# Turning the gated unit's weights at the start of a four-block graph kernel, and loading them turned later

## The chip, the cores and the metric

The kernel runs on one core of a Trainium2 chip. The metric is the device time of one execution in microseconds. TensorE (PE), VectorE (DVE), ScalarE (ACT), GpSimd (POOL) and SyncE (SP) run their own instruction streams and meet at semaphores; transfers are issued on the queues of SP, POOL and ACT and share 16 DMA engines.

## The reference

3125 nodes with 256 features, 50000 edges sorted by target, 16 relations. Four residual blocks follow each other:

```python
x = x + sage(layernorm(x), W_self, W_neigh, bias, src, dst)      # three layers, mean over in-neighbours
x = x + experts(layernorm(x), 8 experts, two per node, gelu)
x = x + gated(layernorm(x), relvectors, w_ih, w_hh, b_ih, b_hh, src, dst, edge_type)
x = x + experts(layernorm(x), 16 experts, two per node, relu)

def gated(h, ...):
    msg = h[src] + relvectors[rel]
    red = segment_sum(msg, dst)
    gi, gh = red @ w_ih.T + b_ih, h @ w_hh.T + b_hh               # w_ih, w_hh: 768 x 256
    r, z = sigmoid(gi[0] + gh[0]), sigmoid(gi[1] + gh[1])
    n = tanh(gi[2] + r * gh[2])
    return (1 - z) * n + z * h
```

## The kernel before

Nodes are cut into 25 tiles of 128 rows. The stages stand one after the other, each in a block that ends in a barrier of all engines.

**build_counts** (L180) makes a table `counts` of 25 x 3200 half-precision numbers on each partition: how many edges go from one node to another. Its memory serves as scratch until the numbers are written. SP loads `dst` and `src` (L261, L262); VectorE packs target, relation and source of an edge into one word (L342 to L347); SP stores the packed edges (L266) and goes on with the five loads of the first layer's weights (`load_layer`, L268). TensorE turns the packed words (L540) and counts edges ahead of each window of five targets (L546); VectorE makes block numbers of these (L358). POOL gathers the blocks (`fetch_rows`, L295), VectorE compares them (L363) and finds where each window begins (L372), and POOL gathers the windows' edges (`fetch_edges`, L299): blocks 0 to 2, then the first edges, then blocks 3 and 4, then edges 1 to 4. TensorE turns the first edges (`turn`, L552), VectorE unpacks them into keys (L384 to L404), and 53 steps run (`step`): VectorE makes one-hot tables (L413), TensorE multiplies them into six banks (L560, L567), ScalarE writes the banks to `counts` (L622). Ahead of the steps TensorE has nothing between L546 and L552. SP waits for all gathers of edges (L270) and then copies `x` into a padded buffer (L271).

**run_layers** and the first experts (`route`, `run_experts`) follow.

**relate** (L1540) mixes the chosen experts' outputs into `x` tile by tile (L1716, L1723), normalizes, and splits each tile into two half-precision parts. TensorE multiplies the parts of all 25 tiles by the counts: tiles 0 to 7 together while the parts come (L1630), the other 17 one after the other in two banks (L1649). VectorE takes a finished sum out of its bank (`keep_sums`, L1750, L1752) into one of two buffers `out`, once the store before has freed it; SP stores it (L1599). A bank is free for the next tile after L1752. On SP's queue the two loads of the gated unit's weights (`load_gru_rows`, L1605 and L1898, 768 KB each) stand between the last normalized tile and the first sum. They land in `w_rows`, 12 KB on each partition.

**gru** (L1901) is the gated unit. SP issues three loads for each of the first tiles (sums, states, source: L1971 to L1973), the two biases after the second tile (L1976). TensorE first turns the weights: 24 transposes of 128 x 128 (L1995) over four banks, which ScalarE (L2070) and VectorE (L2124) copy by turns into `wT`. Then, for each tile, it turns the next tile's sums and states (`turn`, L2005), waits for ScalarE's copy (L2074), and multiplies by `wT` (L2017, L2021); VectorE and ScalarE make gates and candidate of it, from `pre` (L2146) on.

The second experts (`route`, `run_experts`) and `combine` end the kernel. The order of the work is the written order of each engine's instructions; there is no planner.

Of the kernel before, what the change touches and what calls it, by code (L numbers as in the profile page):

```python
# [23 lines left out]
P = 128  # L24
N_NODES = 3125
D = 256
# [153 lines left out]
def build_counts(nc, ins, cst, dr):  # L180
    with ExitStack() as ctx:
# [15 lines left out]
        edges = late[:, 14:14 + WG, NP // 2 - P:NP // 2]  # L197

# [39 lines left out]
        degree_ready, slow_finished = sem("degree_ready"), sem("slow_finished")  # L238
        known = "the table is made on the chip"
        LIMITS = (NBLOCK, NP // SLOW_N, NT // SLOW_S)  # L240
        ALL_MOVED = BANKS * (STEPS + 2)

# [14 lines left out]
        with nc.Block() as block:  # L257

            @block.sync
            def _(sp):  # L260
# [273 lines left out]
            def _(pe):  # L534
# [79 lines left out]
            def _(act):  # L614
                act.dma_start(raw[:, 2], ins["edge_type_16"].rearrange("(p e) -> p e", p=EROWS)).then_inc(edge_loaded, 16)
                nc.scalar.preload_act_table(ACT.Copy)
                act.sem_inc(moved, BANKS * 2)
# [7 lines left out]
                steps(act, step, 0, STEPS - 1)  # L625
# [914 lines left out]
def relate(nc, ins, cst, dr, plan, parts, w_rows):  # L1540
# [3 lines left out]
    with ExitStack() as ctx:  # L1544
# [31 lines left out]
        with nc.Block() as block:  # L1576

            @block.sync
            def _(sp):
# [25 lines left out]
                load_gru_rows(sp, ins, cst, w_rows)  # L1605
# [289 lines left out]
def load_gru_rows(sp, ins, cst, w_rows):  # L1895

    for i, n in enumerate(("L1_gnn_w_ih", "L1_gnn_w_hh")):
        sp.dma_start(w_rows[:, i], ins[n].rearrange("(g p) d -> p g d", p=P)).then_inc(cst.gru_rows_loaded, 16)  # L1898


def gru(nc, ins, cst, dr, w_rows, sums, states, source, result, stats, E, router, router_bias, beta, tokens, logit, choice):  # L1901
# [3 lines left out]
    GC = G // P  # L1905
    with ExitStack() as ctx:
# [4 lines left out]
        wT = sb("wT", [P, 2, KD, G])  # L1911
# [17 lines left out]
        b_loaded, w_turned = sem("b_loaded"), sem("w_turned")  # L1929
        w_ready = [sem(f"w_ready{b}") for b in range(2)]  # L1930
        w_banks = [a[:].rearrange("p i c d -> p (i c d)") for a in ps_t] + [a[:] for a in ps_g]

        def chunk(n):

            i, g = n // GC, n % GC
            return wT[:, i, :, g * P:(g + 1) * P], w_banks[n % len(w_banks)][:, 0:D].rearrange("p (c d) -> p c d", c=KD)

# [20 lines left out]
        with nc.Block() as block:  # L1958
# [28 lines left out]
            def _(pe):  # L1987
                pe.wait_ge(cst.gru_rows_loaded, 32)

                for n in range(2 * GC):  # L1990
                    i, g = n // GC, n % GC
# [74 lines left out]
            def _(act):  # L2066
                nc.scalar.preload_act_table(ACT.Sigmoid)
                for n in range(0, 2 * GC, 2):
                    act.wait_ge(w_turned, n + 1)
                    nc.scalar.copy(*chunk(n)).then_inc(w_ready[0], 1)  # L2070
# [50 lines left out]
            def _(dve):  # L2121
                for n in range(1, 2 * GC, 2):
                    dve.wait_ge(w_turned, n + 1)
                    nc.vector.tensor_copy(*chunk(n)).then_inc(w_ready[1], 1)  # L2124
# [86 lines left out]
def four_blocks(nc, ins, out):  # L2211
# [4 lines left out]
    dr.own, dr.hn, dr.red = scratch("own", NP), scratch("hn", NP), scratch("red", NP)  # L2216
    dr.packed = nc.dram_tensor("packed", [N_EDGES + 2 * P, 1], I32, kind="Internal").ap()
# [84 lines left out]
```

## Time and profile before

| | before |
|---|---|
| median of 3 runs | 1658.71 us (1658.2 to 1660.55) |
| the profiled execution, its own time | 1659.02 us |
| its span, first to last instruction | 1657.3 us |
| TensorE busy, share | 1489.1 us, 90% |
| VectorE busy, share | 842.8 us, 51% |
| ScalarE busy, share | 512.6 us, 31% |
| GpSimd busy, share | 342.6 us, 21% |
| mean granted TensorE clock | 0.927 |
| bytes moved by DMA | 158.07 MB, 95 GB/s |

The shares are means over stages with different limits: in the counts VectorE and TensorE are both always busy, at the start neither is. What one place is worth is read from that place's timeline. The granted clock is 1.00 at 2.4 GHz and 0.50 at 1.2 GHz; it changes between the two many times in the span. A row that ends in [2.13 <-DVE ...] says how long its engine had idled before it and what ended that.

### The profile page before, as it was taken

How to read it: one execution, taken by the hardware profiler on the slowest of the kernel's cores; microseconds unless marked ns; L12 is line 12 of the kernel's file. 1: busy time of each engine (PE TensorE's matmuls, PEld its weight loads, DVE VectorE, ACT ScalarE, POOL GpSimd, SP SyncE). 2: the span in 40 equal slices, each digit the busy share in tenths (PEclk: the TensorE clock that was granted, in tenths of full speed). 3: DMA queues.
4: the chain of work that ended last, by engine and by line, in shares of the span. 5: the costliest groups of instructions: out<-in, count | busy, mean ns of one | idle time of the engine just before them, and what ended most of it. 6: DMA issues, size and time to landing. Idle time of an engine off the chain costs nothing. (4 is left out here: it accounts for less than half of the span.)

```text
span 1657.3 us, 33214 instructions
## 1 busy us (share of the span) xinstructions
PE 1489.1 (90%) x8652; PEld 1053.1 (64%) x8652; DVE 842.8 (51%) x2413; ACT 512.6 (31%) x1331; POOL 342.6 (21%) x393
## 2 busy tenths in 40 slices
PE   4795999999999999994999976899999849999977
PEld 3684754458444855553999962344666639999975
DVE  6996842233233357786233326511688872333327
ACT  2574410013000311111455446300223314555444
POOL 5000210013000310002555540000001224555530
PEclk9855999999999999995999998999999859999989
DMA  4000321124112332222223329500322245332436
GB/s 121 9 0 13 100 89 51 51 82 131 51 44 63 121 100 85 79 83 99 90 97 121 122 83 269 172 22 32 102 67 67 88 171 165 121 122 95 149 98 190
DMA packets 133645, 158.07 MB, mean 95 GB/s; under 512 B 16065, under 2 KB 118834, under 8 KB 133266
## 3 DMA queue, kind: packets, MB, share of 16 engines
q1 hardware_dynamic: 121810, 125.57, 24.4%
q0 software_dynamic: 11680, 31.61, 6.2%
q8 instruction: 25, 0.41, 0.1%
q14 instruction: 34, 0.28, 0.1%
q10 hardware_dynamic: 96, 0.20, 0.0%
HBM read 102.59 MB, written 57.93 MB: 97 GB/s over the span
## 5 line engine op out<-in xcount | busy, mean ns | idle before, releaser
L922 PE MATMUL layer_ps<-parts,counts 128*128 128x512 f16 x1875 | 409.1, 379 | 1.2 <-issue 0.6
L922 PEld LDWEIGHTS layer_ps<-parts,counts 128*128 (+1 forms) x1875 | 183.3, 98 | 217.7 <-issue 2.7
L1495 ACT ACTIVATE experts_hT<-experts_ps_h,experts_b_col 128x128 f32<-128x128 f32 x456 | 167.6, 368 | 205.4 <-PE experts_ps_h L1470 179.0
L1478 PE MATMUL experts_ps_y<-experts_rows,experts_hT 128*128 128x256 f32 x688 | 163.2, 380 | 0.1
L1416 POOL DMA_INDIRECT experts_fetched<-tokens,experts_index x116 | 112.1, 966 | 174.1 <-DVE experts_row L1524 139.5
L823 POOL TENSOR_TENSOR parts<-layer_rest,gru_rows 128x256 f32 (+2 forms) x75 | 54.5, 726 | 391.6 <-DVE layer_rest L798 391.6
L1519 DVE COPY experts_xT<-experts_ps_x 128x256 f32<-128x256 f32 x114 | 48.4, 425 | 168.0 <-PE experts_ps_x L1459 167.9
L1478 PEld LDWEIGHTS experts_ps_y<-experts_rows,experts_hT 128*128 128x128 f32 x688 | 124.3, 191 | 13.8 <-ACT experts_hT L1495 0.4
L984 DVE COPY layer_total<-layer_ps 128x256 f32<-128x256 f32 x75 | 31.9, 425 | 183.0 <-PE layer_ps L922 180.1
L1423 POOL DMA_INDIRECT chosen<-experts_y,experts_row x116 | 114.7, 989 | 43.5 <-issue 36.2
L1470 PEld LDWEIGHTS experts_ps_h<-experts_xT,experts_rows 128*128 128x128 f32 x976 | 120.1, 194 | 4.0 <-DVE experts_xT L1512 0.9
L754 ACT COPY layer_hT<-layer_ps_t 128x256 f32<-128x256 f32 x75 | 27.7, 369 | 305.2 <-PE layer_ps_t L721 304.6
L1470 PE MATMUL experts_ps_h<-experts_xT,experts_rows 128*128 128x128 f32 x976 | 120.6, 277 | 0.5 <-DVE experts_xT L1512 0.5
L1470 PEld LDWEIGHTS experts_ps_h<-experts_xT,gru_rows 128*128 128x128 f32 x848 | 104.5, 194 | 3.8 <-DVE experts_xT L1512 0.9
L1470 PE MATMUL experts_ps_h<-experts_xT,gru_rows 128*128 128x128 f32 x848 | 105.2, 278 | 0.5 <-DVE experts_xT L1512 0.5
L622 ACT CAST counts<-ps_counts 128x500 f32 (+1 forms) x159 | 81.3, 584 | 63.1 <-PE ps_counts L567 63.1
L560 PE MATMUL ps_counts<-is_place,is_row 128*128 128x125 f16 x636 | 82.5, 295 | 18.4 <-DVE is_place L413 17.3
L1649 PE MATMUL relate_ps<-parts_rel,counts 128*128 128x512 f16 x425 | 93.7, 384 | 2.1 <-DVE relate_out L1752 2.1
L2017 PE MATMUL gru_ps_g<-gru_wT,gru_xT 128*128 128x512 f32 x200 | 90.2, 593 | 0.2 <-ACT gru_xT L2074 0.2
L560 PEld LDWEIGHTS ps_counts<-is_place,is_row 128*128 128x128 f16 x636 | 68.2, 126 | 20.0 <-issue 17.7
L1526 DVE TENSOR_TENSOR experts_y<-experts_ps_y,experts_b_all 128x256 f32 x114 | 48.4, 425 | 59.1 <-PE experts_ps_y L1478 59.1
L742 PE MATMUL layer_ps_n<-gru_rows,layer_hT 128*128 128x256 f32 x300 | 78.1, 383 | 0.0
(323 smaller groups left out, 2050.8 us busy)
## 6 DMA issues: line engine op xcount, KB each, us to landing
experts_rows<-in_L_ffn_w SPq DMA_DIRECT2D x32, 512.0 KB, 5.4
gru_rows<-x SPq DMA_DIRECT2D x75, 128.0 KB, 2.2
own<-layer_own SPq DMA_DIRECT2D x75, 128.0 KB, 1.7
layer_own_in<-own SPq DMA_DIRECT2D x75, 128.0 KB, 2.1
h<-layer_out SPq DMA_DIRECT2D x50, 128.0 KB, 1.7
gru_rows<-h SPq DMA_DIRECT2D x50, 128.0 KB, 2.1
gru_rows<-chosen SPq DMA_DIRECT2D x25, 256.0 KB, 4.0
combine_y<-chosen SPq DMA_DIRECT2D x25, 256.0 KB, 3.7
```

Source lines behind the costliest of these rows:

```text
L560: last = nc.tensor.matmul(bank[:, j * PLACES:(j + 1) * PLACES], is_row[b][:, a, :, j], is_place[b][:, a, :, j], start=j == 0, stop=False, ...
L622: nc.scalar.copy(cst.counts[:, :, bass.ds((it * BANKS + a) * SUB * WIN, SUB * WIN)].rearrange("p s (j n) -> p s j n", j=SUB), ps[b * BANKS ...
L742: last = nc.tensor.matmul(ps[b][:, 0:D], hT[b][:, c, :], weights[:, c, lo:lo + D], start=c == 0, stop=c == KD - 1)
L823: nc.gpsimd.tensor_tensor(parts[live, bass.ds(t, 1), D:2 * D].rearrange("p a d -> p (a d)"), rest[b][live, :], cst.lo_scale[live, :], ALU. ...
L922: last = nc.tensor.matmul(ps[b][:], cst.counts[:, s, bass.ds(t * P, P)], parts[:, s, :], start=s == 0, stop=s == NT - 1)
L1416: pool.indirect_dma_start(fetched[:, b, :], None, dr.tokens, bass.IndirectOffsetOnAxis(ap=index[:, b:b + 1], axis=0)).then_inc(fetch_done[ ...
L1423: pool.indirect_dma_start(dr.chosen, bass.IndirectOffsetOnAxis(ap=row[:, b:b + 1], axis=0), y[:, b, :], None).then_inc(y_stored[b], 16)
L1470: last = nc.tensor.matmul(ps_h[c][:, 0:P], up[b][:, i, c * P:(c + 1) * P], xT[:, i, :], start=i == 0, stop=i == KD - 1)
L1478: last = nc.tensor.matmul(ps_y[:, 0:D], hT[:, c, :], down[b][:, c, :], start=c == 0, stop=c == KH - 1)
L1495: nc.scalar.activation(hT[:, c, :], ps_h[c][:, 0:P], function, bias=b1_col[:, bass.ds(e * KH + c, 1)]).then_inc(hT_ready, 1)
L1649: last = nc.tensor.matmul(ps[bank][:], cst.counts[:, s, bass.ds(t * P, P)], parts[:, s, :], start=s == 0, stop=s == NT - 1)
L2017: nc.tensor.matmul(ps_g[d][:], xT[d][:, i, c, :], wT[:, i, c, 0:2 * D], start=i == 0 and c == 0, stop=i == 1 and c == KD - 1)
```

## The change

The weights of the gated unit are loaded, turned and stored at the start of `build_counts`. SP issues four loads of 384 rows each (pieces of 1 KB) into unused columns of `counts`, ahead of the layer's loads. TensorE turns them, 24 transposes over the six banks of the counts, between the counting of edges and the transpose of the first edges; ScalarE alone copies them to another place in `counts`. SP then waits for these twelve copies and stores the turned weights to a buffer `gru_wT`, 12 KB to a row. TensorE waits for the copies before the first step, and ScalarE waits for the store before step 16, which overwrites the place. In `relate` the two loads now read the turned weights, 6 KB to each partition, at the same place of SP's queue; in `gru` the transposes, their copies and the buffer `wT` are gone, and the products read `w_rows`.

```diff
@@ build_counts, SP
                 sp.wait_ge(zeroed, 1)
+                for i, n in enumerate(("L1_gnn_w_ih", "L1_gnn_w_hh")):
+                    for g in range(2):
+                        half = i * 2 + g
+                        sp.dma_start(w_home(half), ins[n][g * 3 * P:(g + 1) * 3 * P, :].rearrange("(c p) d -> p c d", p=P).bitcast(
+                            I32)).then_inc(w_loaded, 16)
                 load_layer(sp, ins, cst, 0)
+                sp.wait_ge(w_kept, 4 * 3)
+                sp.dma_start(dr.gru_wT.rearrange("p (s g) -> p s g", s=2 * KD), w_after.bitcast(F32)).then_inc(w_stored, 16)
                 for g in range(WG):
                     sp.wait_ge(edges_loaded[g], 16)
...
                 sp.wait_ge(filled, 16 * 2)
+                sp.wait_ge(w_stored, 16)
@@ build_counts, TensorE
+                pe.wait_ge(w_loaded, 16 * 4)
+                for n in range(4 * 3):
+                    rows_of, bank, _ = w_chunk(n)
+                    if n >= len(ps):
+                        pe.wait_ge(w_kept, n - len(ps) + 1)
+                    for c in range(KD):
+                        last = nc.tensor.transpose(bank[:, c * P:(c + 1) * P], rows_of[:, c * P:(c + 1) * P], cst.ident[:])
+                    last.then_inc(w_turned, 1)
                 pe.wait_ge(tiles_kept, 1)
                 turn(0, 0).then_inc(edges_turned, 1)
+                pe.wait_ge(w_kept, 4 * 3)
                 steps(pe, step, 0, 4)
@@ build_counts, ScalarE
+                for n in range(4 * 3):
+                    _, bank, turned_rows = w_chunk(n)
+                    act.wait_ge(w_turned, n + 1)
+                    nc.scalar.copy(turned_rows, bank.rearrange("p (c d) -> p c d", c=KD)).then_inc(w_kept, 1)
                 act.sem_inc(moved, BANKS * 2)
...
-                steps(act, step, 0, STEPS - 1)
+                steps(act, step, 0, 16)
+                act.wait_ge(w_stored, 16)
+                steps(act, step, 16, STEPS - 1)
@@ relate, SP
-                load_gru_rows(sp, ins, cst, w_rows)
+                load_gru_weights(sp, cst, dr, w_rows)
@@
-def load_gru_rows(sp, ins, cst, w_rows):
-
-    for i, n in enumerate(("L1_gnn_w_ih", "L1_gnn_w_hh")):
-        sp.dma_start(w_rows[:, i], ins[n].rearrange("(g p) d -> p g d", p=P)).then_inc(cst.gru_rows_loaded, 16)
+def load_gru_weights(sp, cst, dr, w_rows):
+
+    for i in range(2):
+        sp.dma_start(w_rows[:, i].rearrange("p c d -> p (c d)"), dr.gru_wT[:, i * 6 * D:(i + 1) * 6 * D]).then_inc(
+            cst.gru_weights_loaded, 16)
@@ gru
-        wT = sb("wT", [P, 2, KD, G])
+        wT = w_rows[:].rearrange("p i c d -> p i (c d)").rearrange("p i (k g) -> p i k g", k=KD)
@@ gru, TensorE
-                pe.wait_ge(cst.gru_rows_loaded, 32)
-
-                for n in range(2 * GC):
-                    i, g = n // GC, n % GC
-                    if n >= len(w_banks):
-                        pe.wait_ge(w_ready[n % 2], (n - len(w_banks)) // 2 + 1)
-                    for c in range(KD):
-                        last = nc.tensor.transpose(w_banks[n % len(w_banks)][:, c * P:(c + 1) * P],
-                                                   w_rows[:, i, g, c * P:(c + 1) * P], cst.ident[:])
-                    last.then_inc(w_turned, 1)
-                for done in w_ready:
-                    pe.wait_ge(done, GC)
+                pe.wait_ge(cst.gru_weights_loaded, 32)
```

The copies of the transposes on ScalarE and VectorE in `gru` (L2068 to L2070, L2122 to L2124) go as well.

On TensorE, at the start of `build_counts`, the rows stood so (`ps_edges` holds the turned edges, `ps_small` the counts of edges, `ps_counts` the banks of the steps):

```order
L540 MATMUL ps_edges<-ident,counts 125x80 x5
L546 MATMUL ps_small<-ones,counts 128x1 x25
L552 MATMUL ps_edges<-ident,counts 128x128
L245 UNCONDITIONAL_BRANCH
L245 ISA
L558 ISA
L560 MATMUL ps_counts<-is_place,is_row 128x125 x4
```

With the change:

```order
L560 MATMUL ps_edges<-ident,counts 125x80 x5
L566 MATMUL ps_small<-ones,counts 128x1 x25
L597 MATMUL ps_counts<-ident,counts 128x128 x24
L572 MATMUL ps_edges<-ident,counts 128x128
L257 UNCONDITIONAL_BRANCH
L257 ISA
L578 ISA
L580 MATMUL ps_counts<-is_place,is_row 128x125 x4
```

The 24 transposes of the weights (L597) now stand ahead of the transpose of the first edges (L572).

On SP, from the store of the packed edges to the copy of `x`, with the change:

```order
L278 DMA packed<-counts 80x625
L283 DMA counts<-in_L_gnn_w_ih 128x3x256 x2
L283 DMA counts<-in_L_gnn_w_hh 128x3x256 x2
L702 DMA gru_rows<-in_L_gnn_W_self 128x256
L703 DMA gru_rows<-in_L_gnn_W_neigh 128x256
L702 DMA gru_rows<-in_L_gnn_W_self 128x256
L703 DMA gru_rows<-in_L_gnn_W_neigh 128x256
L704 DMA gru_rows<-in_L_gnn_bias 128x256
L287 DMA gru_wT<-counts 512x1x768
L290 DMA x<-in_x 64x12500
```

The four loads of weights (L283) and the store of the turned ones (L287) are new; the other rows stood in this order before (L266, L667 to L669, L271).

On TensorE, at the start of `gru`, the rows stood so (`gru_rows` is `w_rows`, `gru_x_0` and `gru_x_1` a tile's sums and states):

```order
L1995 MATMUL gru_ps_t<-ident,gru_rows 128x128 x4
L1995 MATMUL gru_ps_g<-ident,gru_rows 128x128 x4
L1995 MATMUL gru_ps_t<-ident,gru_rows 128x128 x4
L1995 MATMUL gru_ps_g<-ident,gru_rows 128x128 x4
L1995 MATMUL gru_ps_t<-ident,gru_rows 128x128 x4
L1995 MATMUL gru_ps_g<-ident,gru_rows 128x128 x4
L2005 MATMUL gru_ps_t<-ident,gru_x_0 128x128 x2
L2005 MATMUL gru_ps_t<-ident,gru_x_1 128x128 x2
```

With the change:

```order
L2021 MATMUL gru_ps_t<-ident,gru_x_0 128x128 x2
L2021 MATMUL gru_ps_t<-ident,gru_x_1 128x128 x2
L2021 MATMUL gru_ps_t<-ident,gru_x_0 128x128 x2
L2021 MATMUL gru_ps_t<-ident,gru_x_1 128x128 x2
L2033 MATMUL gru_ps_g<-gru_rows,gru_xT 128x512 x4
L2037 MATMUL gru_ps_n<-gru_rows,gru_xT 128x256 x4
```

The first two tiles' transposes (L2005 before, L2021 now) are the first work, and the product (L2033) comes behind both.

## Rows read from the trace of the kernel before

**Rows 1.** Timeline, 7 to 27 us: start, us, engine, line, work, [idle before <-releaser].

```profile
7.02 0.32 SPq L266 DMA_DIRECT2D packed<-counts  x1
...
7.38 0.42 SPq L667 DMA_DIRECT2D gru_rows<-in_L_gnn_W_self  x1
...
11.30 1.13 POOL L295 DMA_INDIRECT counts<-packed,block_i  x1 [6.41 <-DVE block_i L358]
...
15.35 0.95 POOL L299 DMA_INDIRECT counts<-packed,begin_i  x1 [0.40 <-DVE begin_i L372]
...
17.96 0.45 PE L552 MATMUL ps_edges<-ident,counts 128*128 128x128 f32 x1 [7.77 <-DMA counts<-packed,begin_i]
...
26.39 0.87 PE L560 MATMUL ps_counts<-is_place,is_row 128*128 128x125 f16 x6 [7.98 <-DVE is_place L413]
```

**Rows 2.** Windows: stretch, length, busy us by engine, PEclk, DMA share, GB/s.

```profile
90.00:120.00 30.00, 30.00 (x364) 26.46 (x364) 30.00 (x62) 23.17 (x46) 0.00 (x0) 0.50 0.00 0
```

**Rows 3.** Line L1898, loads of the weights: ns min/median/max, starts; landing.

```profile
L1898 SPq DMA_DIRECT2D gru_rows<-in_L_gnn_w_ih x1: 438/438/438, 1053.6 to 1053.6; - x1
L1898 SPq DMA_DIRECT2D gru_rows<-in_L_gnn_w_hh x1: 620/620/620, 1054.1 to 1054.1; - x1
...
DMA to landing us min/median/max: 5.3/6.1/6.9
```

**Rows 4.** Line L1995, the weights' transposes: ns min/median/max, first and last start.

```profile
L1995 PE MATMUL gru_ps_t<-ident,gru_rows x12: 418/418/445, 1158.0 to 1162.1; 128*128 128x128 f32 x12
...
L1995 PE MATMUL gru_ps_g<-ident,gru_rows x12: 418/418/418, 1158.9 to 1163.0; 128*128 128x128 f32 x12
```

**Rows 5.** Line L2005, the tiles' transposes, same columns.

```profile
L2005 PE MATMUL gru_ps_t<-ident,gru_x x100: 272/273/302, 1163.9 to 1301.3; 128*128 128x128 f32 x100
```

**Rows 6.** Line L1416, the experts' gathers of rows, time to landing.

```profile
DMA to landing us min/median/max: 2.7/2.8/5.3
```

**Rows 7.** DMA issues, 781 to 784 us: KB, us to landing.

```profile
experts_b_all<-in_L_ffn_b SPq DMA_DIRECT2D x1, 1024.0 KB, 4.9
```

**Rows 8.** Timeline of VectorE, within 1053 to 1082 us.

```profile
1062.42 0.42 DVE L1750 COPY relate_mixed<-relate_ps 128x256 f32<-128x256 f32 x1 [3.34 <-DMA red<-relate_out]
```

**Rows 9.** Timeline of TensorE, 1054 to 1078 us.

```profile
1058.63 10.96 PE L1649 MATMUL relate_ps<-parts_rel,counts 128*128 128x512 f16 x50
1071.71 6.60 PE L1649 MATMUL relate_ps<-parts_rel,counts 128*128 128x512 f16 x22 [2.13 <-DVE relate_out L1752]
```

**Rows 10.** Line L1599, the stores of sums, time to landing.

```profile
DMA to landing us min/median/max: 1.7/1.7/4.1
```

**Rows 11.** Windows around the stall in the sums.

```profile
1068.30:1071.72 3.42, 1.29 (x7) 0.41 (x5) 2.21 (x7) 0.00 (x0) 0.00 (x0) 1.00 0.23 77
1071.72:1075.13 3.41, 3.41 (x9) 1.28 (x10) 0.61 (x2) 0.00 (x0) 0.00 (x0) 0.50 0.23 77
```

**Rows 12.** Timeline, every engine, 1148 to 1176 us.

```profile
1157.99 0.35 SPq L1971 DMA_DIRECT2D gru_x<-red  x1
...
1158.86 0.42 SPq L1973 DMA_DIRECT2D gru_before<-x  x1
...
1159.28 0.37 ACT L2070 COPY gru_wT<-gru_ps_t 128x256 f32<-128x256 f32 x1
...
1163.94 1.07 PE L2005 MATMUL gru_ps_t<-ident,gru_x 128*128 128x128 f32 x8 [0.56 <-ACT gru_wT L2070]
...
1165.24 3.70 PE L2017 MATMUL gru_ps_g<-gru_wT,gru_xT 128*128 128x512 f32 x8 [0.24 <-ACT gru_xT L2074]
...
1170.71 0.69 DVE L2146 TENSOR_TENSOR gru_pre<-gru_ps_g,gru_both 128x512 f32<-128x512 f32 x1 [1.93 <-PE gru_ps_n L2021]
```

**Rows 13.** Line L1973 within 1157 to 1163 us, time to landing.

```profile
DMA to landing us min/median/max: 2.1/3.3/6.5
```

**Rows 14.** Windows, start and middle of the gated unit.

```profile
1157.06:1163.88 6.82, 5.35 (x24) 4.84 (x24) 2.55 (x6) 3.44 (x7) 0.59 (x1) 0.50 0.56 172
1175.00:1250.00 75.00, 75.00 (x272) 46.25 (x272) 60.74 (x171) 22.72 (x42) 0.00 (x0) 1.00 0.23 69
```

More of the change, by code:

```diff
@@ L197, in build_counts @@
         edges = late[:, 14:14 + WG, NP // 2 - P:NP // 2]
+        w_after = late[:, 19:19 + 2 * KD, BANK:BANK + 3 * D]
         base = sb("base", [P, NWIN])
@@ L238, in build_counts @@
         degree_ready, slow_finished = sem("degree_ready"), sem("slow_finished")
+        w_loaded, w_turned, w_kept, w_stored = sem("w_loaded"), sem("w_turned"), sem("w_kept"), sem("w_stored")
         known = "the table is made on the chip"
@@ L241, in build_counts, with w_home, w_chunk @@
         ALL_MOVED = BANKS * (STEPS + 2)
+        def w_home(half):
+            return late[:, 5 + half, BANK:BANK + 3 * D].rearrange("p (c d) -> p c d", d=D)
+        def w_chunk(n):
+            i, g = n // (3 * KD), n % (3 * KD)
+            return (w_home(n // 3)[:, n % 3, :].bitcast(F32), ps[n % len(ps)][:, 0:D],
+                    late[:, 19 + i * KD:19 + (i + 1) * KD, BANK + g * P:BANK + (g + 1) * P].bitcast(F32))
         def steps(engine, step, first, last):
@@ L1889, in _ @@
                 last_of(u, use, b)
-def load_gru_rows(sp, ins, cst, w_rows):
-    for i, n in enumerate(("L1_gnn_w_ih", "L1_gnn_w_hh")):
-        sp.dma_start(w_rows[:, i], ins[n].rearrange("(g p) d -> p g d", p=P)).then_inc(cst.gru_rows_loaded, 16)
+def load_gru_weights(sp, cst, dr, w_rows):
+    for i in range(2):
+        sp.dma_start(w_rows[:, i].rearrange("p c d -> p (c d)"), dr.gru_wT[:, i * 6 * D:(i + 1) * 6 * D]).then_inc(
+            cst.gru_weights_loaded, 16)
 def gru(nc, ins, cst, dr, w_rows, sums, states, source, result, stats, E, router, router_bias, beta, tokens, logit, choice):
     G = 3 * D
-    GC = G // P
     with ExitStack() as ctx:
@@ L1928, in gru @@
         ps_n = [pb(f"ps_n{b}", [P, 2, D]) for b in range(2)]
[L1929 to L1933, printed above, removed]
-            i, g = n // GC, n % GC
-            return wT[:, i, :, g * P:(g + 1) * P], w_banks[n % len(w_banks)][:, 0:D].rearrange("p (c d) -> p c d", c=KD)
+        b_loaded = sem("b_loaded")
         loaded = [sem(f"loaded{b}") for b in range(B)]
@@ L1987, in _ @@
             def _(pe):
-                pe.wait_ge(cst.gru_rows_loaded, 32)
-                for n in range(2 * GC):
-                    i, g = n // GC, n % GC
-                    if n >= len(w_banks):
-                        pe.wait_ge(w_ready[n % 2], (n - len(w_banks)) // 2 + 1)
-                    for c in range(KD):
-                        last = nc.tensor.transpose(w_banks[n % len(w_banks)][:, c * P:(c + 1) * P],
-                                                   w_rows[:, i, g, c * P:(c + 1) * P], cst.ident[:])
-                    last.then_inc(w_turned, 1)
-                for done in w_ready:
-                    pe.wait_ge(done, GC)
+                pe.wait_ge(cst.gru_weights_loaded, 32)
                 def turn(b, loads):
@@ L2067, in _ @@
                 nc.scalar.preload_act_table(ACT.Sigmoid)
-                for n in range(0, 2 * GC, 2):
-                    act.wait_ge(w_turned, n + 1)
-                    nc.scalar.copy(*chunk(n)).then_inc(w_ready[0], 1)
                 def copy_turned(t, d):
@@ L2121, in _ @@
             def _(dve):
-                for n in range(1, 2 * GC, 2):
-                    dve.wait_ge(w_turned, n + 1)
-                    nc.vector.tensor_copy(*chunk(n)).then_inc(w_ready[1], 1)
                 dve.wait_ge(b_loaded, 32)
@@ L2216, in four_blocks @@
     dr.own, dr.hn, dr.red = scratch("own", NP), scratch("hn", NP), scratch("red", NP)
+    dr.gru_wT = scratch("gru_wT", P, 2 * KD * 3 * D)
     dr.packed = nc.dram_tensor("packed", [N_EDGES + 2 * P, 1], I32, kind="Internal").ap()
@@ L2264, in four_blocks @@
                     run_experts(nc, cst, dr, "experts0_", weights, ACT.Gelu, plan)
-                cst.gru_rows_loaded = cst.semaphores.stage("gru_rows_")("loaded")
+                cst.gru_weights_loaded = cst.semaphores.stage("gru_weights_")("loaded")
                 with nc.sbuf_tensor("parts_rel", [P, NT, 2 * D], F16) as parts:
```

## Prediction

> **What bounds the kernel now.** I read the page's busy table first, then the timeline at the three places that the change touches (the start, the first mixing, the start of the gated unit), then single lines for landings and durations, then windows for the granted clock. No engine sets the whole span; each place has its own limit.
>
> At the start a chain of transfers does. The packed edges are stored at 7.02, the first gather of blocks goes out at 11.30, the first gather of edges at 15.35, and TensorE, after 7.77 us idle, turns those edges from 17.96 to 18.41 [rows 1]. Everything after it hangs on it: VectorE unpacks the keys, makes one-hot tables, and the first counting product starts at 26.39 [rows 1]. Once the steps run, VectorE and TensorE are both busy 30.00 of 30.00 us [rows 2], so a late start stays late to the end of the counts: no slack takes it up.
>
> In the mixing the sums' products on TensorE set the pace, but for one stall. The two loads of the unit's weights (1.57 MB) leave SyncE's queue just ahead of the first stores of sums. They land 5.3 and 6.9 us after their issues at 1053.6 and 1054.1, so the last lands at 1061.0 [rows 3]. The first store of a sum, behind them, takes 4.1 us where the median is 1.7 [rows 10], and VectorE waits 3.34 us for it, until 1062.42 [rows 8]. The delay runs through the two out buffers until TensorE, done at 1058.63 + 10.96 = 1069.59, stands 2.13 us, to 1071.71 [rows 9]. In that stretch it is busy 1.29 of 3.42 us, and the next 3.41 us are granted 0.50 [rows 11], that is 1.2 GHz.
>
> In the gated unit TensorE is busy 75.00 of 75.00 us at a granted 1.00 [rows 14], so its start counts in full. It spends 1158.03 to 1163.94 on the 24 transposes that the change removes [rows 4, 12].
>
> **The start: a loss.** Four loads of weights (393 KB each) now stand on SyncE's queue at 7.38, ahead of the layer's five [rows 1]. The same bytes, also in pieces of 1 KB, took from 1053.64 to 1061.0, 7.4 us [rows 3]; so they land at about 14.8. Then 24 transposes. The transpose at 17.96 takes 0.45 us [rows 1], as those in the unit at a granted 0.50 (418 ns [rows 4, 14]) and not as those at 1.00 (273 ns [rows 5]); so the pace is that of rows 4: from the first start 1158.03 to the last 1163.0 and 0.42 more, 5.4 us. ScalarE alone keeps the turned rows now, 0.37 us a copy [rows 12], under the 0.43 us from one pair of transposes to the next (4.97 us for 23 steps), so TensorE sets this pace. It ends at 20.2, the edges' transpose at 20.65 and not 18.41: **+2.2**. The edges themselves also come later, since two gathers of the chain share the 16 DMA engines with the weights: a gather lands in 2.8 us in the middle and 5.3 at worst, when expert weights stream beside it [rows 6], 2.5 more. Half of that on each of two gathers puts the edges at 17.9 + 2.5 = 20.4, just behind the transposes: I take **+2.5** in all. Bounds: +0.5 (a first part of a landing as quick as the 1.7 us of a 128 KB store, the rest at the pace of the 1024 KB load that takes 4.9 us [rows 7, 10], lands the weights at 14.1, and the clock rises halfway, which saves 1 us) and +4.9 (both gathers 2.5 late, 17.9 + 5.0, then the 0.45).
>
> VectorE's work behind it (unpacking, the comparison of blocks 3 and 4, the late gathers on POOL's queue) moves along rigidly. What else is added hides: the layer's five loads, four issues later, are wanted only after the counts; SyncE's wait for the twelve copies delays only the store of the turned weights and the copy of x, which lies beside 100 us of counting; if the store ran into the late gathers it would cost the 1 to 2 us by which these are ahead. ScalarE's wait for that store stands before step 16, some 35 us after it was issued: nothing. Its twelve copies run where it has nothing else, and TensorE's wait for the last of them ends while VectorE still makes the keys.
>
> **The mixing: a gain.** The same 1.57 MB now comes in 256 pieces of 6 KB instead of 1536 of 1 KB. The nearest row is the 1024 KB load with 8 KB to a partition: 4.9 us [rows 7]. Fixed part and slope as above give 6.7 us at the most for 1536 KB, or 1060.3 for the last landing; with the first piece as early as now nearer to 1059.8. The store of the first sum lands 1.4 us behind the weights now (1062.4 against 1061.0), and never before 1058.3 + 1.7 = 1060.0; so 1060.5 to 1061.7, some 1.3 us earlier in the middle. TensorE goes on 9.3 us after that landing (1062.42 to 1071.71 [rows 8, 9]) and not before 1069.59, so 1.3 of the 2.13 us go. With 0.8 us idle instead of 2.13 I take it that the clock stays up: the 3.41 us at half rate [rows 11] held 1.7 us of work too little. That is 3.0; I take **-2.8**, since the clock may still fall. Bounds: 0 (long pieces hurry nothing) and -3.9 (2.13 + 1.7).
>
> **The gated unit: about nothing.** 5.9 us of transposes go, but TensorE can't start sooner than the first tile: its third load is issued at 1158.86 and lands in 2.1 us [rows 12, 13], 1160.96. And the removed transposes were what the clock rose on: TensorE worked from 1158.03 to 1163.88 at a granted 0.50, and then at 1.00 [rows 12, 14]. Now the first work stands at 1160.96; the second tile's transposes, which stand ahead of the first product, wait for loads to about 1162.4 and end at 1163.5. If it works as long at the low clock as it did there, 5.85 us, to 1166.8, the product does 1.65 us of its 5.45 (1165.24 to 1170.7 [rows 12]) before, the rest of 3.8 after, and ends at 1170.6, against 1170.7: **0**. Bounds: -2.5 (full clock throughout: 1162.8 + 5.45 = 1168.2) and +0.7 (the rise counted from 1162.4).
>
> The Trainium skill, TensorE: Matmul & The Clock Gate, Part 1, says that the low clock is the default, sustained work lifts it and idling drops it; by that rule taking out the transposes takes out warming work too, which speaks against the change. The trace agrees: 0.50 during the transposes, 1.00 after [rows 14].
>
> **The sum.** The profiled execution took 1659.02 us (span 1657.3), 0.3 above the median of the runs shown. 1659.0 + 2.5 - 2.8 + 0 = **1658.7 us**: no difference that can be measured. A measurement of this kernel can tell 0.2%, 3.3 us.
>
> **Rivals.** *The turns fit into the gap.* Were the weights in by 12.5, the transposes would be over by 17.9 and the start would cost nothing. For it: TensorE idles 7.77 us there. Against: 7.4 us for the same bytes [rows 3]. At a cost of 0.4 (weights in by 13.0): 1656.6. The Trainium skill, DMA: Bandwidth & Descriptors, Anatomy of one DMA, gives 2.0 us plus the bytes at 436 GB/s, fitted on GpSimd's path: an estimate of 5.6 us here, which lands them at 13.0 and makes it +0.4. The trace doesn't agree: 7.4 us [rows 3].
>
> *The unit's turns come back as time.* If the clock at the unit's start stays up or rises at once, its bound of -2.5 holds, and with the whole of the mixing's -3.9 it is 1655.1, without that 1656.2. Against it: TensorE then idles still longer before the first tile than in the profile, where the clock fell.
>
> *The first edges wait behind the weights* (slower). The place is the chain 7.02, 11.30, 15.35 [rows 1]: the packed edges' store and two gathers, all beside 1.57 MB. At the worst of rows 6, 2.5 us on each of three, the edges land at 25.4 and the start costs 7.5: 1659.0 + 7.5 - 2.8 = 1663.7. It decides from the point where the edges land after 20.2, when TensorE is free. For it: the weights now stream over exactly this time; in the profile the DMA engines carry only the layer's 0.6 MB there. Against: the store is ahead of the weights on its queue, and gathers of that length were the exception.
>
> That the change doesn't do what it says is no case here: the order of instructions shows the transposes gone from the unit.
>
> **Chances.** Forecast 0.50, turns in the gap 0.15, turns come back 0.17, edges behind the weights 0.18. Faster by over 0.2% (under 1655.4): the half of the third case that has the mixing's whole gain, and the low ends of the first two, 0.24. Slower (over 1662.0): two thirds of the last, and the forecast's upper end where the mixing gains nothing, 0.17. The rest, 0.59, is no difference. The range reaches from 1654.0 (start +0.5, mixing -3.9, unit -1.6) to 1663.0 (most of the last case).
>
> **What would show it.** The profile of the changed kernel: the transpose of the first edges at 20 to 21, not 17.96, ahead of it 24 transposes of about 0.42 us, and the first product 2 to 3 us after 26.39. In the mixing, a first store of sums under 3.5 us, an idle stretch before the eleventh tile under 1.5 us, and no fall of the clock behind it. In the unit, the first `pre` about as long after the block's first DMA as now (12.7 us [rows 12]). Wrong, if the first edges are turned before 19 or after 23, if the stall stays at 2 us, or if the first `pre` comes over 1.5 us sooner.

## The result and the profile after

The changed kernel takes 1661.53 us (median of 21 runs, 1658.86 to 1666.68), the kernel before beside it 1658.79 (21 runs, 1656.01 to 1661.22): ratio 1.0019, 95% interval 1.0012 to 1.0025. So it is 2 to 4 us slower. 1658.7 and no difference had been forecast. The time lies in the stated range (1654.0 to 1663.0), but the forecast also held that a measurement could tell no less than 3.3 us, and 21 runs of each kernel told 2.7.

The start after, from its timeline:

```profile
7.38 1.00 SPq L283 DMA_DIRECT2D counts<-in_L_gnn_w_ih  x2
...
11.29 1.13 POOL L315 DMA_INDIRECT counts<-packed,block_i  x1 [6.40 <-DVE block_i L378]
...
15.74 5.34 PE L597 MATMUL ps_counts<-ident,counts 128*128 128x128 f32 x24 [5.56 <-DMA counts<-in_L_gnn_w_hh]
...
17.38 0.29 DVE L383 TENSOR_SCALAR counts<-counts,limit_key 128x125 f32<-128x125 f32 x1 [6.92 <-DMA counts<-packed,block_i]
...
18.76 0.94 POOL L319 DMA_INDIRECT counts<-packed,begin_i  x1 [3.82 <-DVE begin_i L392]
...
21.43 0.30 PE L572 MATMUL ps_edges<-ident,counts 128*128 128x128 f32 x1 [0.35 <-DMA counts<-packed,begin_i]
...
29.71 1.55 PE L580 MATMUL ps_counts<-is_place,is_row 128*128 128x125 f16 x12 [7.98 <-DVE is_place L433]
```

The first gather of blocks leaves POOL at 11.29 as before, but VectorE gets its data at 17.38. So the first gather of edges goes out at 18.76 and not 15.35 [rows 1], and the chain behind it is 3.3 to 3.5 us late, up to the first product at 29.71. TensorE is done with the weights at 21.08 and still waits 0.35 us for the edges. The DMA view between 11.3 and 15.2 us has these queues (packets, MB, share of the engines):

```profile
q1 hardware_dynamic: 1468, 1.42, 109.7%
q0 software_dynamic: 1, 0.00, 0.3%
```

q0 carries POOL's gathers, q1 SyncE's loads. With the first gather issued at 11.29, q0 has moved one packet by 15.2. The kernel before, between 11.3 and 13.8 us:

```profile
q0 software_dynamic: 32, 0.06, 9.3%
q1 hardware_dynamic: 80, 0.07, 8.9%
```

The mixing after: the ninth and tenth tile on TensorE, VectorE's wait for the first store of a sum, and the start of the eleventh tile; then the landings of the weights (L1933), and those of the sums' stores (L1634).

```profile
1060.63 10.96 PE L1684 MATMUL relate_ps<-parts_rel,counts 128*128 128x512 f16 x50
...
1062.89 0.42 DVE L1785 COPY relate_mixed<-relate_ps 128x256 f32<-128x256 f32 x1 [1.81 <-DMA red<-relate_out]
...
1072.17 8.16 PE L1684 MATMUL relate_ps<-parts_rel,counts 128*128 128x512 f16 x37 [0.58 <-DVE relate_out L1787]
```

```profile
DMA to landing us min/median/max: 4.9/5.6/6.3
```

```profile
DMA to landing us min/median/max: 1.7/1.7/2.5
```

The first store lands in 2.5 us and not 4.1 [rows 10], VectorE waits 1.81 us for it and not 3.34 [rows 8], and TensorE stands 0.58 and not 2.13 us [rows 9]. That looks as forecast. But the weights themselves landed hardly sooner: first issue 1055.6, last landing 6.3 us after 1056.1, that is 6.8 us against 7.4 [rows 3].

The unit's start after, timeline and windows (the columns of rows 11):

```profile
1159.83 1.08 PE L2021 MATMUL gru_ps_t<-ident,gru_x 128*128 128x128 f32 x4 [6.55 <-DMA gru_before<-x]
...
1162.36 1.12 PE L2021 MATMUL gru_ps_t<-ident,gru_x 128*128 128x128 f32 x4 [1.44 <-DMA gru_before<-x]
...
1163.27 5.85 PE L2033 MATMUL gru_ps_g<-gru_rows,gru_xT 128*128 128x512 f32 x8
...
1170.88 0.69 DVE L2156 TENSOR_TENSOR gru_pre<-gru_ps_g,gru_both 128x512 f32<-128x512 f32 x1 [3.41 <-PE gru_ps_n L2037]
```

```profile
1157.60:1167.80 10.20, 6.53 (x14) 3.58 (x15) 0.69 (x1) 1.44 (x3) 0.00 (x0) 0.50 0.90 238
1167.80:1175.00 7.20, 7.20 (x26) 4.27 (x26) 3.08 (x8) 1.37 (x3) 0.00 (x0) 1.00 0.04 12
```

The block's first load stands at 1156.59, so the first `pre` comes 14.3 us behind it, before 12.7 [rows 12]. The low clock lasts 10.2 us, in the kernel before 6.8 [rows 14], and the first products' eight matmuls take 5.85 us where 3.70 stood [rows 12].

### The profile page after: what moved, and what is told of

Read it like the earlier page. It is cut to its first block and busy times, and to the rows that moved or that the text cites. A ratio compares the mean times of both kernels' runs of the same rounds, so it can differ in the third digit from the quotient of the medians.

```text
span 1659.0 us, 33222 instructions
## 1 busy us (share of the span) xinstructions
PE 1489.6 (90%) x8652; PEld 1053.7 (64%) x8652; DVE 840.4 (51%) x2407; ACT 515.0 (31%) x1337; POOL 342.9 (21%) x393
## 5 line engine op out<-in xcount | busy, mean ns | idle before, releaser
L580 PE MATMUL ps_counts<-is_place,is_row 128*128 128x125 f16 x636 | 82.5, 295 | 18.4 <-DVE is_place L433 17.3
L2033 PE MATMUL gru_ps_g<-gru_rows,gru_xT 128*128 128x512 f32 x200 | 92.4, 606 | 0.2 <-ACT gru_xT L2087 0.2
```

The source lines that it names most:

```text
L580: last = nc.tensor.matmul(bank[:, j * PLACES:(j + 1) * PLACES], is_row[b][:, a, :, j], is_place[b][:, a, :, j], start=j == 0, stop=False, ...
L2033: nc.tensor.matmul(ps_g[d][:], xT[d][:, i, c, :], wT[:, i, c, 0:2 * D], start=i == 0 and c == 0, stop=i == 1 and c == KD - 1)
```

## The experiments

The theories, at first: the gathers at the start wait behind the weights (rival: TensorE's transposes hold the edges up); long pieces hurry the loads in the mixing (rival: something else shortens the stall); the transposes taken out of the unit were what the clock rose on (rival: the unit gains their time). When the second fell, a third question came: what makes the stall.

| kernel | first product, us | first store of a sum, us | stall, us | 16 KB code packet, us from the sums' start | first sum to unit's first load, us | from there to first `pre`, us | ratio to before |
|---|---|---|---|---|---|---|---|
| before | 26.4 | 4.1 | 2.13 | 1.4 | 99.4 | 12.7 | |
| before, again | 26.5 | 3.9 | 1.94 | 1.3 | 97.5 | 12.3 | |
| long_pieces | 26.5 | 3.8 | 1.86 | 1.3 | 97.2 | 12.4 | 1.0000 (0.9991 to 1.0009) |
| sp_marks | 26.4 | 4.2 | 2.26 | 1.5 | 97.8 | 12.7 | 0.9998 (0.9989 to 1.0007) |
| loads_store | 31.0 | 3.9 | 1.94 | 1.2 | 97.5 | 12.7 | 1.0023 (1.0013 to 1.0033) |
| front_only | 30.5 | 2.8 | 0.86 | 18.1 | 96.2 | 12.3 | 1.0011 (1.0002 to 1.0020) |
| pe_turns | 26.3 | 2.8 | 0.87 | 18.1 | 96.3 | 12.4 | 0.9992 (0.9983 to 1.0001) |
| changed | 29.7 | 2.5 | 0.58 | 17.4 | 96.0 | 14.3 | 1.0019 (1.0012 to 1.0025) |
| changed, again | 30.6 | 2.7 | 0.80 | 18.0 | 96.1 | 13.9 | |
| edges_first | 29.9 | 2.7 | 0.70 | 17.9 | 96.3 | 13.7 | 1.0019 (1.0007 to 1.0030) |
| after_sp_marks | 29.7 | 3.2 | 1.26 | 18.5 | 96.7 | 13.1 | 1.0023 (1.0010 to 1.0035) |
| warm | 30.8 | 2.6 | 0.66 | 18.4 | 96.2 | 11.2 | 1.0017 (1.0008 to 1.0026) |
| turn_in_gap | 26.3 | 3.0 | 1.05 | 13.8 | 96.6 | 14.0 | 0.9987 (0.9978 to 0.9996) |
| gap_warm | 26.4 | 2.7 | 0.73 | 13.9 | 96.3 | 12.1 | 0.9983 (0.9973 to 0.9993) |

All but the last column are from one profile each; the store is the longest landing among the first ones of its line. The packet (a block of code that an engine fetches over the queue called instruction) is the nearest one of 16 KB behind the first sum, from the trace's DMA records; it is not the same block in all rows, see pe_turns.

**front_only**: the kernel before with the start of the changed one; the mixing and the unit stay.

Against the changed kernel:

```diff
-                load_gru_weights(sp, cst, dr, w_rows)
+                load_gru_rows(sp, ins, cst, w_rows)
...
-                pe.wait_ge(cst.gru_weights_loaded, 32)
+                pe.wait_ge(cst.gru_rows_loaded, 32)
+
+                for n in range(2 * GC):
...
```

> Only the start of the change: the weights are loaded, turned and stored at the start, the mixing and the gated unit stay as before and read the weights as given. Theory 1 (the loss lies at the start): first edges turned at 21.4 as in the changed kernel, not 17.96, first counting product at 29.7, and 3.3 us slower than before, more than the whole change (+2.7). Rival (the loss lies in the gated unit's clock, the start is taken up later): no slower than 1 us.

First product at 30.5, 4.1 us late. The unit starts as before (12.3). But the stall is 0.86 us, with the loads of 1 KB pieces untouched. That is one reason why the whole time is 1.8 us longer (1.0011) and not the 3.3 expected.

**long_pieces**: the kernel before, the weights in the mixing loaded in 6 KB pieces.

```diff
-ins[n].rearrange("(g p) d -> p g d", p=P)
+ins[n].rearrange("(p g) d -> p g d", p=P)
```

> The kernel before, with the weights' loads in the mixing in pieces of 6 KB (six successive rows to a partition), and the copies of their transposes strided to make up for it; nothing at the start. Theory 1 (the mixing's gain comes from the shorter loads): the first store of a sum lands in 2.5 us, not 4.1, the idle time of TensorE before the eleventh tile falls from 2.13 to 0.6 us and the clock stays at 1.00 behind it: 2 to 3.5 us faster than before. Rival (the gain is an accident of the clock): stall gone, but under 1 us faster.

Stall 1.86 us, ratio 1.0000. From first issue to last landing 7.0 us against 7.4 and, in the second profile of the kernel before, 7.1. Long pieces are worth 0.1 to 0.4 us there, and don't remove the stall. With front_only, the forecast's reason for the mixing is refuted from both sides.

**edges_first**: the changed kernel, the first edges' transpose ahead of the 24.

```diff
+                pe.wait_ge(tiles_kept, 1)
+                turn(0, 0).then_inc(edges_turned, 1)
                 for n in range(4 * 3):
...
```

> The changed kernel with the transpose of the first edges ahead of the 24 transposes of the weights on TensorE; loads as in the change. Theory 1 (the first gather waits behind the weights on the DMA engines): its data still land near 17.3, the edges near 21.4, the transpose stays there, and the time is that of the changed kernel within 0.5 us, or up to 1 us slower since the weights' turns then run into the unpacking. Rival (the order on TensorE is what delays the edges): the transpose moves to 18 to 19 and the time falls by 2.5 to 3 us.

```profile
21.50 0.45 PE L572 MATMUL ps_edges<-ident,counts 128*128 128x128 f32 x1 [11.29 <-DMA counts<-packed,begin_i]
21.74 5.33 PE L599 MATMUL ps_counts<-ident,counts 128*128 128x128 f32 x24
```

TensorE is free for 11.29 us and the edges still come at 21.5. The order on TensorE isn't the cause.

**turn_in_gap**: the changed kernel, the weights' loads behind all gathers of edges on SyncE's queue, the 24 transposes and the copies behind step 10, where TensorE waits for VectorE anyway.

```diff
+                load_layer(sp, ins, cst, 0)
+                for g in range(WG):
+                    sp.wait_ge(edges_loaded[g], 16)
                 for i, n in enumerate(("L1_gnn_w_ih", "L1_gnn_w_hh")):
...
-                load_layer(sp, ins, cst, 0)
                 sp.wait_ge(w_kept, 4 * 3)
...
+                steps(pe, step, 4, EARLY_STEPS)
                 pe.wait_ge(w_loaded, 16 * 4)
                 for n in range(4 * 3):
...
-                steps(pe, step, 4, 12)
+                steps(pe, step, EARLY_STEPS, 12)
...
```

> The changed kernel with the weights' loads behind all gathers of edges on SyncE's queue, and the 24 transposes between the tenth and the eleventh step, where TensorE idles 9.3 us while VectorE unpacks the other keys. Theory 1: the first edges are turned at 17.96 and the first product starts at 26.4 again, the start costs 0, the rest of the change stays: 3.3 us faster than the changed kernel, 0.5 us faster than before. Rival (the loss does not come from the start): within 1 us of the changed kernel.

```profile
26.32 1.55 PE L581 MATMUL ps_counts<-is_place,is_row 128*128 128x125 f16 x12 [7.98 <-DVE is_place L434]
...
46.59 4.89 PE L608 MATMUL ps_counts<-ident,counts 128*128 128x128 f32 x24
55.95 1.56 PE L581 MATMUL ps_counts<-is_place,is_row 128*128 128x125 f16 x12 [4.48 <-DVE is_place L434]
```

The first product is back at 26.3 and the transposes lie inside the gap, with 4.48 us of it left. Ratio 0.9987: faster than both kernels, by 2.2 us than the one before, where 0.5 had been expected. Its three places don't add up to that: start 0, mixing -0.9, unit +1.5 us against the kernels with the old code there; see the sum below.

**warm** and **gap_warm**: the changed kernel and turn_in_gap, each with 13 transposes of the identity at the start of the unit, into a bank that isn't in use yet.

```diff
             def _(pe):
+                for _ in range(13):
+                    nc.tensor.transpose(ps_s[:, 0, 0, :], cst.ident[:], cst.ident[:])
                 pe.wait_ge(cst.gru_weights_loaded, 32)
```

> The changed kernel with 13 transposes of the identity into an unused bank at the start of the gated unit, ahead of the wait for the first tile; their results are not used. Theory 1 (the removed transposes were what lifted the clock while the first tile's loads were on their way): the clock is back at 1.00 some 3.4 to 7 us after the unit's first DMA, not 11, the first pre comes 11.5 to 12.7 us after it and not 14.3, and the time falls by 1.5 to 2.5 us against the changed kernel. Rival (the later first pre comes from the loads): first pre stays at 14 us, time as the changed kernel or up to 0.5 us above.

> The weights loaded behind the edges and turned in the gap of the second unpacking, as in the run before, and the 13 transposes of the identity at the start of the gated unit. Theory 1: both effects add: start at 17.96 and 26.4 as before the change, first pre 11.5 to 12.7 us after the unit's first DMA; 1.5 to 2.5 us faster than with the turns in the gap alone, 3.5 to 4.5 us faster than before. Rival (the clock's phase decides, not the work): no faster than the turns in the gap alone, 2 us faster than before.

warm, the first product and windows at the unit's start:

```profile
1165.29 3.60 PE L2035 MATMUL gru_ps_g<-gru_rows,gru_xT 128*128 128x512 f32 x8
```

```profile
1159.50:1162.60 3.10, 3.00 (x13) 2.63 (x13) 0.00 (x0) 1.28 (x1) 0.59 (x1) 0.51 0.55 161
1162.60:1171.00 8.40, 6.45 (x24) 3.77 (x24) 0.97 (x2) 1.17 (x2) 0.00 (x0) 1.00 0.86 233
```

TensorE works from 1159.57 on the identity, is granted 1.00 from about 1162.6, and the products take 3.60 us, not 5.85. The first `pre` comes 11.2 us behind the first load, where the changed kernel had 14.3 and 13.9. So the low clock set most of that start. gap_warm is another case:

```profile
1155.00 1.79 PE L2021 MATMUL gru_ps_s<-ident 128*128 128x128 f32 x13 [3.51 <-PEq L1616]
...
1160.37 4.97 PE L2040 MATMUL gru_ps_g<-gru_rows,gru_xT 128*128 128x512 f32 x8
```

There the clock was still up when the 13 began. They were through in 1.79 us, the clock fell as they ended (0.53 in the mean from 1156.7 to 1163.5), and the products took 4.97 us, hardly less than the 5.49 of turn_in_gap. Its first `pre` comes 12.1 us behind the first load and not 14.0, but 1.4 of these 1.9 us lie in an earlier start of the products, behind a second tile whose last load landed in 2.2 us and not 3.6. So the transfers have a part in the unit's start, and the 13 transposes did not lift the clock in both runs. The 1.5 to 2.5 us that each was expected to save in the whole time are not shown: the intervals of warm and the changed kernel overlap almost wholly, those of gap_warm and turn_in_gap too.

**before_again** and **after_again** are second profiles of the two kernels, without an edit, to see what one profile is worth.

> The kernel before, once more, for a second profile. Theory 1 (the stall of TensorE of 2.13 us in the mixing and the low clock behind it belong to the one execution that was profiled): a stall of another length, under 2 us or no low clock behind it, with the loads unchanged; start and gated unit as in the first profile within 0.5 us. Rival (the stall comes from the short pieces each time): 2 us and the low clock again.

> The changed kernel, once more, for a second profile. Theory 1: the first edges are turned at 21 to 22 and the first product starts 3 to 4 us later than before in this one too, and the first pre of the gated unit comes 13.5 to 15 us after its first DMA, not 12.7. Rival (accidents of one execution): either of them within 1 us of the kernel before.

The second profile of the kernel before has the stall (1.94 us), but no fall of the clock behind it, where the first had 3.41 us at 0.50 [rows 11]: first sum to unit's first load 97.5 us and not 99.4. The fall was of one execution.

**loads_store**: the kernel before with the loads and a store of the weights as they come, no transposes.

```diff
+                for i, n in enumerate(("L1_gnn_w_ih", "L1_gnn_w_hh")):
...
                 load_layer(sp, ins, cst, 0)
+                sp.wait_ge(w_loaded, 16 * 4)
+                sp.dma_start(dr.gru_wT.rearrange("p (s g) -> p s g", s=2 * KD), late[:, 5:5 + 2 * KD, BANK:BANK + 3 * D].bitcast(F32)).then_inc(w_stored, 16)
...
```

> The kernel before with the four early loads of the weights and a store of them to the new buffer as they come, not turned (that copy is not used; the later mixing and unit are those of before). Theory (the gathers wait behind the weights): first block gather lands at 17 us or later, first edges turned at 21.2 to 22.0, first product 29.4 to 30.6, ratio at the end 1.0005 to 1.0025. Rival (the 24 transposes make the delay, the transfers at most half a us): edges turned by 18.5, first product by 27. For the mixing the rule of the instruction packet holds as above: with a 16 KB packet between 1059 and 1062.4 us a stall of 1.8 us or more, without one 0.5 to 1.1 us.

```profile
17.44 0.28 DVE L376 TENSOR_SCALAR counts<-counts,limit_key 128x125 f32<-128x125 f32 x1 [7.02 <-DMA counts<-packed,block_i]
...
18.82 0.94 POOL L312 DMA_INDIRECT counts<-packed,begin_i  x1 [3.92 <-DVE begin_i L385]
...
22.55 0.45 PE L565 MATMUL ps_edges<-ident,counts 128*128 128x128 f32 x1 [12.40 <-DMA counts<-packed,begin_i]
```

The transfers alone make the whole delay, here 4.6 us: the first gather waits as in the changed kernel, and the edges behind it wait beside the store, which goes out at 15.99 without transposes to wait for. The edges came 0.6 us later than the theory's upper bound, the first product 0.4.

**pe_turns**: the kernel before with 24 transposes of the identity on TensorE where the change has the weights' own; no transfers.

```diff
+                for n in range(24):
+                    nc.tensor.transpose(ps[n // 2 % len(ps)][:, n % 2 * P:(n % 2 + 1) * P], cst.ident[:], cst.ident[:])
                 pe.wait_ge(tiles_kept, 1)
                 turn(0, 0).then_inc(edges_turned, 1)
```

> The kernel before with 24 transposes of the identity on TensorE between the counting of edges and the turn of the first edges: the place of the weights' transposes, without loads, copies and store (their results are thrown away). Theory for the start (the gathers wait behind the weights, not TensorE): the transposes run from about 10.5 to at most 16.5 us in TensorE's idle stretch; first edges turned at 17.7 to 18.3, first product 26.0 to 26.7, ratio 0.9990 to 1.0005. Rival (TensorE's transposes are what delays the edges): first product 28 or later. Theory for the mixing (a packet of code): if the packet at 1060 us is TensorE's, it moves and the stall falls to 0.5 to 1.1 us; if it stays, the stall stays at 1.9 to 2.1 us.

```profile
10.04 4.88 PE L572 MATMUL ps_counts<-ident 128*128 128x128 f32 x24
17.92 0.45 PE L552 MATMUL ps_edges<-ident,counts 128*128 128x128 f32 x1 [3.00 <-DMA counts<-packed,begin_i]
...
1068.62 11.61 PE L1651 MATMUL relate_ps<-parts_rel,counts 128*128 128x512 f16 x53 [0.87 <-DVE relate_out L1754]
```

The transposes cost the start nothing. And 1050 us later the stall is 0.87 us: 24 instructions whose results are thrown away did to the mixing what the change did. The DMA view shows what differs there. Kernel before, 1059.5 to 1062.5 us, busy tenths of the engines in 40 slices, and the instruction queue:

```profile
DMA  9999999999998877554312001011000000000000
...
q8 instruction: 1, 0.02, 2.3%
```

pe_turns, 1057.5 to 1060.5 us:

```profile
DMA  9999999999999997621000000000000000000000
```

In the kernel before, a packet of 16384 bytes of code starts at 1060.04 and holds one DMA engine for 1.10 us, just where the loads end and the first stores come; the last packets trickle to 1062.2, 3.6 us behind the first sum (1058.63). In pe_turns no such packet falls there, and the engines are quiet at 1059.1, 2.3 us behind the first sum (1056.80).

The block of code did not move back by 17 us; it came sooner. Every profile has 25 such packets, and in pe_turns each from the second on comes sooner than its counterpart in the kernel before: the fourteenth, 1060.0 before, at 1001.9, and the fifteenth, 1146.3 before, at 1074.9. In all seven profiles with 24 transposes ahead of the first step this fifteenth one falls 17.4 to 18.5 us behind the first sum. With them behind step 10 it comes 13.8 and 13.9 us behind; there the first store is quick, and a later one takes 3.7 and 3.6 us.

The DMA records don't name the engine of a packet, but they show that the late stores wait for the one that carries the code. In sp_marks (below) the packet lasts from 1061.09 to 1062.19. From its end on the last sixteen 1 KB pieces of the stores run one at a time, the last from 1063.20, and take one sixteenth of the 16 engines' time (1062.19 to 1063.25 us):

```profile
q1 hardware_dynamic: 17, 0.02, 6.2%
```

In the other four profiles with the packet there the last ten or more pieces run one at a time too. In these five the first store lands 1.1 to 1.7 us behind the last of the weights, in the nine others 0.35 to 0.43, whether the weights come in pieces of 1 KB or of 6 KB. The difference is about the 0.97 to 1.11 us of the packet.

**sp_marks** and **after_sp_marks**: 12 and 6 increments of an unused semaphore on SyncE at the start.

```diff
                 sp.wait_ge(zeroed, 1)
+                for _ in range(12):
+                    sp.sem_inc(counted_code, 1)
```

> The kernel before with 12 increments of an unused semaphore on SyncE ahead of the layer's loads: no work is added, only SyncE's code behind them lies further on. Theory (a packet of code): the first store of a sum is late (3.8 to 4.1 us) and TensorE stands 1.9 to 2.1 us before the eleventh tile only where a 16 KB packet of the instruction queue occupies a DMA engine between 1059 and 1062.4 us, as in all three profiles of kernels with the old start. If that packet holds SyncE's code, it moves by tens of us: first store 2.5 to 3.0 us, stall 0.5 to 1.1 us, time 1 to 2.5 us under the kernel before (ratio 0.9985 to 0.9994). If it holds another engine's code, it stays, and so does the stall. Rival (the old start itself, its memory or the state of the clock makes the stall): stall 1.9 to 2.1 us and store 3.8 to 4.1 us wherever the packet lies; time as before, 0.9995 to 1.0005.

> The changed kernel with 6 such increments on SyncE. Theory (a packet of code): packets at about 1006 and 1078 us move if they are SyncE's; where none starts between 1059 and 1062.4 the first store stays at 2.5 to 2.8 us, the stall at 0.5 to 0.9 us and the ratio at 1.0015 to 1.0025; where one does, store 3.8 or more, stall 1.8 or more and 1.0025 to 1.0035. Rival: store and stall as in the changed kernel wherever the packets lie.

Neither moved the packet (1.5 and 18.5 us): it isn't SyncE's code, and pe_turns moved it by TensorE's alone. sp_marks has the packet and a stall of 2.26 us. after_sp_marks has none and 1.26, above the 0.5 to 0.9 that was expected. Its first store took 3.2 us, but landed 0.36 us behind the last weights as in the other kernels without the packet; the weights themselves were slower, 7.5 us from first issue to last landing, not 6.8 to 7.0 as in the changed kernel. So without the packet the stall is 0.6 to 1.3 us, with it at the loads' end 1.9 to 2.3, in 14 of 14 profiles.

## Why the prediction was wrong, step by step

*The start, +2.5: right mechanism, wrong size.* The weights landed at 15.7, 8.3 us after the first issue, not 7.4; the transposes took 5.34 us (5.4 forecast) and ended at 21.1, not 20.2. The gathers were mis-sized: "half of that on each of two gathers", 1.25 us each, but the first one took 6.1 us to land and not 2.5, since it moved one packet while the weights streamed. The second gather lost nothing (2.7 us from its issue to the edges' transpose, 2.6 before). First product +3.3 us, +4.2 in the second profile. The Trainium skill, DMA: Bandwidth & Descriptors, Queues, rings and completion order, says that each DMA engine takes turns between the queues that it has work for, a packet of typically 9 to 17 descriptors at a time. The trace, whose packets here are single pieces, doesn't show such turns: one packet of the gathers' queue beside 1468 of the loads' in 3.9 us; no run tells whether the gather was held at the DMA engines or ahead of them. So the third rival was the case at its first gather. It was priced with 2.5 us on each of three transfers, where one of them lost 3.6.

*The mixing, -2.8: the step that failed.* "The same 1.57 MB now comes in 256 pieces of 6 KB" is worth 0.1 to 0.6 us of landing, and "1.4 us behind the weights now" was not the load's doing: most of it was the packet's. The stall went down because the transposes, put at the start, stand ahead of all that follows on TensorE, so that the block of code once fetched at 1060.0, as the loads end, is fetched at 1006.2. The stall lost 1.1 to 1.6 us, where 1.3 had been forecast, and the signs named for the mixing came true: by another cause, so by luck. The Trainium skill, Runtime: NRT & Kernel Launch, Instruction fetch mechanics, says that instructions come in blocks of 16 KiB over a queue of the sequencer's own, and that this is mostly hidden. The trace agrees on the size for this queue (16384 bytes); hidden it was for TensorE, which ran from 1058.63 to 1069.59 without a gap, but not for the store that shared a DMA engine with it, which landed in 3.8 to 4.2 us where the other profiles have 2.5 to 3.2. The size was wrong too: 1.7 us of the 3.0 behind the -2.8 was the fall of the clock, which the second profile and three more with the stall don't have. From the first sum to the unit's first load, with the packet 97.5 us (mean of the four profiles without that fall), in the two profiles of the changed kernel 96.0: **-1.5**.

*The unit, 0: mis-sized.* The mechanism held (no warming work, a longer low clock), but two terms were too small. The second tile's last load was taken at 2.1 us, the least of rows 13; it took 3.4, in the kernel before 3.3, so that tile's transposes began 5.8 us behind the unit's first load and not 4.4. And "if it works as long at the low clock as it did there, 5.85 us" counted from the first tile's transposes. After those TensorE idled 1.44 us, and the clock rose at 1167.8, 11.2 us behind the first load and not 8.8. The upper bound of +0.7 counted from the second tile, and it came to more: with the transposes 12.3 to 12.7 us to the first `pre`, mean 12.5 of seven profiles; in the changed kernel 14.3 and 13.9: **+1.6**, in three other kernels with its unit 13.1 to 14.0. In those five the first product starts 5.8 to 6.8 us behind the first load and takes 5.3 to 5.9 us; in the seven it starts 6.8 to 7.3 us behind and takes 3.6 to 3.7. What the prediction cites of the Trainium skill, TensorE: Matmul & The Clock Gate, Part 1, agrees with the trace here: without the warming work 1.2 GHz for 10.2 us, not 6.8.

*The sum.* Start +3.7 (means of two profiles), mixing -1.5, unit +1.6, forecast as +2.5, -2.8 and 0: +3.8 against 2.0 to 4.1 us measured (0.0012 to 0.0025 of 1658.8). Stages that the change doesn't touch differ by 1 to 2 us between two profiles of one kernel, so the terms are good to about that. One term is in no sum: from the first product to the first sum the five profiles without the 24 transposes take 1032.2 to 1033.6 us, the nine with them 1030.1 to 1032.9, in the mean 1.6 less. That would make turn_in_gap faster, which its three places don't; no run shows where it comes from.

*What stays open:* where the first gather is held, why the weights of after_sp_marks landed late, what makes the 1.6 us ahead of the first sum, and what warming the unit is worth in the whole time.

## What to carry to other kernels

Before moving a transfer to an idle stretch, look for a latency chain through the same DMA engines: an idle TensorE at the start was waiting for gathers that a bulk load then held up, and the same loads behind the gathers cost nothing. Work that a place is rid of may have been what raised its clock; throwaway work in its place gave that back in one of two runs. And take a stall that one profile shows from a second profile, too, before pricing its removal.

## What had not been expected of the hardware

A block of code is fetched by an engine that also carries data: 16384 bytes, 1.0 to 1.1 us on one of them in the five profiles where it fell at the end of the loads, and the stores' pieces on that engine waited behind it. When a block is fetched is set by the instructions ahead of it on TensorE: 24 useless transposes at 10 us brought the fourteenth block from 1060.0 to 1001.9 us, away from the loads' end, and took 1.1 us off a stall there, at a ratio of 0.9992 (0.9983 to 1.0001) to the kernel without them.
